# A graph layer on eight cores: adjacency loads of 2 MB and a ring placed by bytes

### Which function is being tuned?

```python
# x (8192, 64), adj (8192, 8192), W (64, 128), all float32
h = maximum(layernorm(x), 0)
deg = sum(adj, axis=1, keepdims=True)
nb_agg = adj @ h / maximum(deg, 1.0)
out = concatenate([h, nb_agg], axis=1) @ W.T
return x + relu(out)
```

### What was edited?

Blocks 0 and 1 come in loads of 2 MB, in which each of the 128 partitions gets 16 KB in one piece, where it got 8 KB. Blocks 2 and 3 keep their loads. There are 26 loads instead of 38. The ring keeps its size (24,576 float32 columns, 12 MB), but a load lies behind the one before it and not in a numbered slot; `placed` works out for each load the latest earlier one whose bytes it covers, and the load waits for that one to be given back. Each load has a semaphore of its own. The lists of what VectorE adds and where degrees are computed are adapted: in block 0 TensorE takes 24 tiles of single loads (28 before), in block 1 it takes 16, as before.

```diff
-LOADS = ((4,) * 16, (8,) * 8, (16,) * 4, (16, 12, 9, 7, 5, 4, 4, 3, 2, 2))
+LOADS = ((8,) * 8, (16,) * 4, (16,) * 4, (16, 12, 9, 7, 5, 4, 4, 3, 2, 2))
...
-ADDED = tuple((0, k) for k in (5, 6, 7, 9, 10, 12, 13, 14, 15)) \
-    + tuple((1, k) for k in (0, 1, 2, 4, 5, 6)) \
+ADDED = tuple((0, k) for k in (2, 3, 4, 6, 7)) \
+    + tuple((1, k) for k in (0, 1, 2)) \
...
-    [((0, k), "load", k, 0, 4) for k in (0, 1, 2, 3, 4, 8, 11)] + [((1, 1), "sum", 15, 0, 4)],
-    [((1, 3), "load", 3, 0, 8), ((1, 7), "sum", 6, 0, 8), ((1, 7), "load", 7, 0, 8)],
+    [((0, k), "load", k, 0, 8) for k in (0, 1, 5)] + [((1, 0), "sum", 7, 0, 8)],
+    [((1, 3), "sum", 2, 0, 16), ((1, 3), "load", 3, 0, 16)],
...
-TURN_AFTER = ((1, 2), (2, 0), None)
+TURN_AFTER = ((1, 0), (2, 0), None)
-FINISH_AFTER = ((1, 3), (2, 1), (3, 0))
+FINISH_AFTER = ((1, 0), (2, 1), (3, 0))
...
+def placed(columns, ring):
+
+    at, over, here = [], [], 0
+    for i, n in enumerate(columns):
+        if here + n > ring:
+            here = 0
+        at.append(here)
+        under = [j for j in range(i) if at[j] < here + n and here < at[j] + columns[j]]
+        over.append(max(under, default=None))
+        here += n
+    return at, over
...
-    SLOT = max(tiles * WIDTHS[b] for b, _, tiles in loads)
-    SLOTS = 12
+    RING = 24576
+    ring_at, given_back = placed([tiles * WIDTHS[b] for b, _, tiles in loads], RING)
...
         def loaded(i):
-            slot = i % SLOTS * SLOT
-            return ring[:, slot:slot + width(i)]
+            return ring[:, ring_at[i]:ring_at[i] + width(i)]
...
         def landed(i):
-            return slot_landed[i % SLOTS], 16 * (i // SLOTS + 1)
+            return load_landed[i], 16
...
             for i in range(len(loads)):
-                if i >= SLOTS:
-
-                    sp.wait_ge(loads_used, i - SLOTS + 1)
-                if i >= SLOTS + all_added[0]:
-
-                    sp.wait_ge(loads_added, i - SLOTS + 1)
+                j = given_back[i]
+                if j is not None:
+                    sp.wait_ge(loads_used, j + 1)
+                    if j >= all_added[0]:
+                        sp.wait_ge(loads_added, j + 1)
                 src = adj[before:before + P * width(i)].rearrange("(p e) -> p e", p=P)
-                sp.dma_start(loaded(i), src).then_inc(slot_landed[i % SLOTS], 16)
+                sp.dma_start(loaded(i), src).then_inc(load_landed[i], 16)
```

More of the change, by code:

```diff
@@ L76, in sem @@
             return ctx.enter_context(nc.semaphore(name))
-        ring = sb("ring", SLOTS * SLOT)
+        ring = sb("ring", RING)
         x_sb = sb("x_sb", NT * D)
@@ L111, in gnn_layer @@
         w_landed = sem("w_landed")
-        slot_landed = [sem(f"slot_landed{s}") for s in range(SLOTS)]
+        load_landed = [sem(f"load_landed{i}") for i in range(len(loads))]
         ident_zeroed = sem("ident_zeroed")
```

### What does the profiler show before the change?

The page is one execution under the profiler, slowest core; times in us unless marked ns, Lnnn a source line. Parts: engine busy times, 40 slices in busy tenths (PEclk is TensorE's granted clock), DMA queues, the critical chain, the costliest instruction groups (busy, mean ns, idle before and its releaser), DMA issues.

```text
span 118.9 us, 1811 instructions; the slowest of 8 cores (116.9 to 118.9 us)
## 1 busy us (share of the span) xinstructions
PE 85.1 (72%) x772; PEld 43.4 (37%) x772; DVE 71.7 (60%) x96; ACT 12.1 (10%) x23; POOL 1.3 (1%) x13
## 2 busy tenths in 40 slices
PE   0000009999999999395756859986899764999991
PEld 0000003224223232031112327643458654888960
DVE  0003858769689599999865167577700791039852
ACT  4000552120300410000000210000011000000000
POOL 4000000000000000000000000000000000000000
PEclk9999999999999999999999999999999999599998
DMA  3998999999999999999999999999999999998200
GB/s 100 370 224 298 317 320 353 322 355 347 353 336 317 350 377 314 325 344 350 336 336 347 361 336 336 328 339 342 353 350 333 322 314 320 314 329 276 78 3 11
DMA packets 6343, 36.09 MB, mean 303 GB/s; under 512 B 960, under 2 KB 1728, under 8 KB 2496
## 3 DMA queue, kind: packets, MB, share of 16 engines
q1 hardware_dynamic: 6192, 35.92, 90.5%
q10 hardware_dynamic: 144, 0.07, 0.3%
HBM read 35.72 MB, written 0.26 MB: 303 GB/s over the span
## 4 chain that ended last, share of the span: by engine, by line
DMA 61%; PE 30%; DVE 4%; issue 2%; ACT 1%; DVEq 0%
DMA ring<-adj 53%; PE agg L368 19%; DMA x_sb<-x 8%; PE quarters L385 8%; DVE h L262 1%; DVE neg_mean L260 1%; PE agg L422 1%; PE h_tr L414 1%; PE proj L408 1%; DVE h L282 1%; PE deg L397 1%; ACT sq L205 1%; DVE neg_mean L261 0%; DVE tmp L327 0%; DVE result L334 0%
## 5 line engine op out<-in xcount | busy, mean ns | idle before, releaser
L368 PE MATMUL agg<-ring,h 128*64 128x128 f32 (+2 forms) x512 | 63.0, 394 | 9.2 <-DMA ring<-adj 9.1
L368 PEld LDWEIGHTS agg<-ring,h 128*64 128x64 f32 x512 | 32.3, 142 | 41.2 <-issue 21.1
L303 DVE TENSOR_TENSOR acc<-acc,ring 128x2048 f32<-128x2048 f32 (+5 forms) x18 | 32.7, 1817 | 5.8 <-DMA ring<-adj 4.6
L303 DVE TENSOR_TENSOR acc<-ring 128x2048 f32<-128x2048 f32 (+1 forms) x4 | 8.6, 2156 | 11.1 <-DMA ring<-adj 11.1
L385 PE MATMUL quarters<-ring,ones 128*32 128x512 f32 (+2 forms) x136 | 12.9, 483 | 3.0 <-DMA ring<-adj 3.0
L414 PE MATMUL h_tr<-ident,h 128*128 128x128 f32 x4 | 1.1, 428 | 17.9 <-DVE h L282 17.9
L260 DVE TENSOR_REDUCE neg_mean<-x_sb 128x16 f32<-128x1024 f32 (+1 forms) x5 | 5.0, 999 | 10.7 <-DMA x_sb<-x 10.7
L233 ACT COPY quarters_sb<-quarters 128x128 f32<-128x128 f32 (+2 forms) x4 | 1.5, 373 | 66.7 <-PE quarters L385 66.7
L414 PEld LDWEIGHTS h_tr<-ident,h 128*128 128x128 f32 x4 | 0.7, 217 | 17.9 <-issue 17.9
L270 DVE TENSOR_REDUCE var<-sq 128x16 f32<-128x1024 f32 (+1 forms) x5 | 5.0, 1002 | 3.4 <-ACT sq L205 3.4
L205 ACT ACTIVATE sq<-h 128x1024 f32<-128x1024 f32 (+1 forms) x5 | 4.4, 886 | 24.4 <-DVE h L262 24.4
(11 more groups left out here) (31 smaller groups left out, 19.6 us busy)
## 6 DMA issues: line engine op xcount, KB each, us to landing
ring<-adj SPq DMA_DIRECT2D x29, 1024.0 KB, 28.7
x_sb<-x SPq DMA_DIRECT2D x1, 2048.0 KB, 9.9
ring<-adj SPq DMA_DIRECT2D x1, 768.0 KB, 34.3
ring<-adj SPq DMA_DIRECT2D x1, 576.0 KB, 34.8
ring<-adj SPq DMA_DIRECT2D x2, 256.0 KB, 24.8
ring<-adj SPq DMA_DIRECT2D x1, 448.0 KB, 31.8
ring<-adj SPq DMA_DIRECT2D x1, 320.0 KB, 30.9
ring<-adj SPq DMA_DIRECT2D x2, 128.0 KB, 16.8
```

Of the source, the lines that this page charges most:

```text
L303: nc.vector.tensor_tensor(acc[b][:, 0:width(i)], so_far, loaded(i), ALU.add).then_inc(loads_added, upto - counted[0])
L368: last = nc.tensor.matmul(agg[b][half * D:(half + 1) * D, 0:W], h[:, tile * D:(tile + 1) * D], loaded(i)[:, t * W:(t + 1) * W], start=(til ...
```

### How fast was the old version?

| | before |
|---|---|
| time, median of 3 runs | 121.68 us (120.57 to 121.77) |
| the profiled execution's own time | 120.95 us |
| span of its slowest core (core 7) | 118.9 us |
| spans of the eight cores | 116.9 to 118.9 us |
| PE (TensorE) busy | 85.1 us, 72% |
| DVE (VectorE) busy | 71.7 us, 60% |
| ACT (ScalarE) busy | 12.1 us, 10% |
| DMA, mean over the span | 303 GB/s, 36.09 MB |

### Faster or slower?

The kernel needs nearly the same time, 0.49% more.

| | before | after |
|---|---|---|
| time, median of 20 runs each | 120.94 us | 121.61 us |
| range of the runs | 120.29 to 122.29 | 120.83 to 122.68 |
| ratio to before, 95% interval | | 1.0049 (1.0026 to 1.0072) |
| the profiled execution's own time | 120.95 us | 121.02 us |
| spans of the eight cores, mean | 117.8 us | 118.3 us |

What follows compares the result with a forecast made beforehand. The prediction took the adjacency stream to bound the kernel until block 2's last load lands, then an unchanged tail. 121.7 - 1.6 us from larger pieces gives 120.1; it predicted 120.2 us, range 118.0 to 122.3.

Steps and rivals of the forecast that it cites:

- the forecast gain: Blocks 0 and 1, 25.2 MB in 16 KB pieces: 349 GB/s, 2.2% more than 341, saving 1.6 us.
- where the stream rules: From 36 us the kernel waits for adjacency loads, until block 2's last lands at 100.65 us; only the stream's pace counts.
- a tail that the change leaves alone: After block 2's last landing: TensorE is the limit for block 3's 15 us, which the diff leaves unchanged.
- a fixed part of 17 ns in every piece: Straight line through 384 ns (8 KB) and 155 ns (some 3 KB): about 17 ns fixed, 752 ns for 16 KB.
- the term of 1.6 us saved: Saving from 16 KB pieces over the 74 us that blocks 0 and 1 take at 341 GB/s.
- the way to the other side: Strongest rival: 16 KB pieces 1.5% slower, stream 1.1 us longer, 122.8 us; slower by over 1% had chance 0.15.
- I add nothing: TensorE's slightly larger backlog at block 1's end is worked off during block 2, before 100 us; nothing added.
- The forecast longer gaps: TensorE waits in longer gaps during blocks 0 and 1; no size given.
- adds, ring and placement: VectorE keeps up, a 2 MB add taking 4.6 us against about 6 us transfer; ring space returns well before needed.

### Why was the prediction wrong?

The forecast was 120.2 us, 1.2% faster than the 121.7 us then known (its sum, 121.7 - 1.6, gives 120.1); measured was 1.0049 of the time before (1.0026 to 1.0072), 121.61 against 120.94 us. The time lies inside the range of 118.0 to 122.3 us, and the direction was wrong.

**Main cause: there was next to no cost per piece to save, and the 2 MB loads in 16 KB pieces are complete later when all eight cores stream.** On one core alone a 16 KB piece takes 627 ns and two of 8 KB take 2 x 314 ns, so the forecast gain had no source. In the trace after, the last load of block 2 lands at 100.6 us in the mean of the cores, 1.0 us later than before, and the span is 0.5 us longer. One run keeps the whole change, 2 MB loads, placement, semaphores and the new shares of degrees, and only fetches each 16 KB as two 8 KB pieces lying 1 MB apart in memory: 0.9972 of the time before (0.9942 to 1.0002), with that load landing at 98.8 us, level with the 99.0 us of a kernel with 1 MB loads on the same chip. So how a load is cut into pieces decides whether there is a loss.

That the 16 KB piece slows the stream is not shown. A landing is the last of the 16 marks of a load, one for each DMA engine. With 8 KB pieces 1 MB apart the mean of the marks is still 0.7 us later than with 1 MB loads, much as in the kernel after (0.6 us later than before). What changes is how far the last mark lies behind that mean: 1.2 us, against 2.2 us with 1 MB loads and 2.2 to 3.3 us in the five eight-core profiles with 16 KB pieces (2.6 us in the kernel after). The loss may thus be a slower stream of 2 MB loads, which the other layout hides by finishing more evenly. These are single profiles. Piece size and the place of the pieces in memory changed together, so which of the two matters is open, and as no eight-core kernel with 16 KB pieces ran on that chip, the comparison of the two ratios goes over two chips.

**Half right: where the stream rules.** The forecast was that the end is the landing of block 2's last load plus a tail that the change leaves alone, and that only the pace of the stream counts. The later landing came with a longer time, but the tail isn't rigid: block 3 gave 0.7 us back, since the last load came only 0.3 us later and TensorE was idle for less of block 3 (0.2 us for 0.6). The rigid tail was read off the slowest core before, whose chain leaves DMA at 100.65 us and whose clock falls to 1.2 GHz right there (0.64 in the mean from 100 to 104 us). On the other seven cores the last transfer in the chain ends between 105.3 and 110.4 us, inside block 3.

**Wrong, the failed step: a fixed part of 17 ns in every piece.** It was read off two stretches, 341 GB/s with 8 KB pieces and 318 GB/s with small ones, with a straight line to 752 ns for 16 KB. Both rates were those of eight cores at once. The undisturbed durations in the same traces are 309 ns for 8 KB and 611 ns for 16 KB, a fixed part of about 7 ns (2 x 309 - 611), and what a piece really took was 385 and 776 ns. The 76 ns over the undisturbed 309 were never a cost of the piece: on one core alone the mean was 314 ns and the stream ran at 421 GB/s, against 341 with eight cores. Even there 16 KB pieces took 627 ns, only 0.2% less than two times 314, and block 2's last load landed at 79.5 us with either piece. With eight cores 776 ns is 0.7% more than two times 385. So the term of 1.6 us saved should have been near zero. The Trainium skill's page HBM Reference, section Specifications (TRN2), says that the two cores of a memory domain share its bandwidth, and that a core alone measures well above its share; its figures are about 425 GB/s alone and 358 with both streaming. The trace agrees on the first (421) and lies 5% under the second (341, all eight streaming).

**Right in kind, wrong in weight: the way to the other side.** It was put at "bigger pieces don't pay", 1.5% slower and 122.8 us, with a chance of 0.15 for a loss over 1%. They were 0.7% slower, so the sign was right, the size half. The row on which it leaned, 234 GB/s while x came in 16 KB pieces, was weak evidence, and the sign may be luck: 234 is the lowest of the eight cores (up to 281 GB/s), after the change that stretch, which has pieces of 16 KB only, ran at 257 GB/s in the slowest core, and on one core alone the stretch from 3 to 10 us ran at 411 and 419 GB/s.

**Half right: "I add nothing" for TensorE's backlog.** The forecast said that what is left at the end of block 1 is worked off before 100 us. It isn't on the slowest core, where the chain is TensorE's from 82.77 us on: the 2 MB load that lands then is multiplied in 5.36 us, against 3.67 us for the one before it, as the granted clock falls to 1.2 GHz behind a wait of 3.44 us, and 3.59 us of degrees follow in one burst. The forecast longer gaps thus cost clock as well, 0.951 to 0.971 in the mean of each core for 0.980 to 1.000. The run with 8 KB pieces has the same low clock (0.949 to 0.971) and no loss, so that isn't the main cause. What the backlog costs is small in the mean of the cores. With 1.9 us of those degree tiles left out, TensorE goes from that landing to block 3 in 3.5 us, 0.2 us less than in the kernel after; with them doubled it takes 4.8 us, and the time is 1.0121 of before (1.0038 to 1.0205). The slack here is near zero, and on the two slowest cores of the profile after no transfer is in the chain any more from 95.8 us on, before block 2 has landed.

**Right: adds, ring and placement.** VectorE's busy time fell from 71.7 to 68.5 us, and the additions of 2 MB kept up. The placement by bytes and the semaphores alone gave 0.9992 (0.9959 to 1.0025), no difference.

**Open.** With only block 1 put back to 1 MB loads the ratio was 1.0044 (1.0000 to 1.0087), with only block 0 put back 1.0084 (1.0039 to 1.0129). The loss doesn't divide by the number of 16 KB pieces; in the second, two cores had a granted clock of 0.65 and 0.63 in the 4 us in which the burst began. Why 2 MB loads come later by the mean of the marks when eight cores stream, and why pieces 1 MB apart finish more evenly, was not found, and the split of the 1.0 us between a slower stream and less even engines isn't settled.

### What carries over to other kernels?

When the DMA engines show a full share, look at the shortest durations of a packet beside the mean: if they lie far apart (309 and 385 ns here), something other than the piece's own cost sets the pace (here it went when the other seven cores were idle: 314 ns), and fewer, larger pieces saved nothing. Don't fit a fixed cost per piece to rates taken under contention. Larger loads also gather work on TensorE and VectorE behind one landing, so if a transfer is enlarged, time the same load in smaller pieces too, and check what follows the last load of a stage.

### What did the runs show of the hardware that wasn't expected?

- **How the pieces are cut changes how evenly a load finishes.** At block 2's last load the last mark is 1.2 us behind the mean of the 16 where the 2 MB loads come in 8 KB pieces 1 MB apart, 2.2 us with 1 MB loads in 8 KB pieces, and 2.2 to 3.3 us in the five eight-core profiles with 16 KB pieces. At the end of block 1 it is 1.1 us, 1.7 us, and 1.7 to 2.7 us. On the same chip the mean is 0.7 us later in the first than in the second (97.5 and 96.9 us, 97.54 and 96.86 unrounded), and the load still lands 0.2 us earlier. This is one profile of eight cores for each.
- **The 16 KB pieces are no slower on a core alone**: 627 ns for two times 314, where eight cores have 776 for two times 385.
- **With larger loads TensorE's clock fell more often.** In the profile after, each core's granted clock is at 1.2 GHz for 6.8 or 10.2 us in all between 39 and 87 us; before, that is so on two cores of eight, for 3.4 us each. With the 2 MB loads in 8 KB pieces it is 6.8 or 10.2 us as well, and that kernel took no longer than the kernel before.
- **A fast stream uncovers the burst.** On one core alone the kernel with 2 MB loads has a span of 111.3 us, the kernel before 106.4 us (one profile each). The chain of the kernel before, from the last addition of block 1:

```profile
76.50 2.30 DVE acc L303
78.85 1.93 PE quarters L385 x32
80.78 3.62 PE agg L368 x48
84.41 0.54 PE deg L397 x4
```

and of the kernel with 2 MB loads:

```profile
75.78 4.44 DVE acc L314
80.26 3.66 PE quarters L396 x64
83.92 5.35 PE agg L379 x64
89.27 0.54 PE deg L408 x4
```

The addition ends 1.4 us later, and twice the degree tiles and 5.35 us of multiplications for 3.62 follow it: block 1's degrees are turned at 89.27 us and not at 84.41, which is the whole difference of the spans. With eight cores the kernel with 2 MB loads in 8 KB pieces, which has the same burst, loses nothing (0.9972), so the slower stream seems to hide it.
